# Three moves in a mixture-of-experts kernel: where the accumulators are loaded, where tokens are rounded, and which queue stores the first operands

## The chip, the cores and the metric

The kernel runs on one core of one Trainium2 chip. The metric is the device time of one execution in microseconds. Before the change it is 2171.66 us, the median of three runs that lie between 2169.94 and 2172.65 us.

## What is computed

4096 tokens of width 256 pass through eight experts and one shared expert, each a gated feed-forward layer with 1024 inner features. The experts' outputs are weighted per batch row, mixed with the shared one, and added to the input.

```python
g = einsum('bsd,edf->ebsf', h, Wg); u = einsum('bsd,edf->ebsf', h, Wu)
expert_outs = einsum('ebsf,efd->ebsd', silu(g) * u, Wd)
expert_output = einsum('be,ebsd->bsd', gating_probs, expert_outs)
shared = einsum('bsf,fd->bsd', silu(h @ Sg) * (h @ Su), Sd)
x = x + (1.0 - sg) * expert_output + sg * shared
```

## The kernel before

**Precision.** Everything is fp32, but the products run on TensorE in a rounded format (fp32r). So each operand is kept as a pair: "hi", the rounded value, and "lo", what is left of it. A product of pairs is three matmuls of 128x128 by 128x512 (lines 473 to 475 for gate and up, 484 to 486 and 532 to 534 for down). ScalarE (ACT) rounds, VectorE (DVE) subtracts to get the rest.

**Tiling.** The shared expert is handled as a ninth one, so there are NE = 9. The tokens form NP = 4 pairs of two tiles of 512. A group g is one expert with one pair, 36 groups in all; group 0 to 3 is the first expert, 4 to 7 the second, and so on. A group has NF = 8 units f, each of 128 inner features, so that n = 8g + f counts 288 units. Gate and up of both tiles of a unit together are a 2x2 block product, made with seven products instead of eight (Strassen's scheme), for which sums of weights (`stage`) and of tokens (`hsum`) are needed.

**A unit on the engines.** TensorE (PE) makes the seven products of unit n in four PSUM banks, with the down products of unit n - 2 between them. ACT copies the bank of the first product (`p1_copied`, line 744), the second intermediate (line 762), the seventh product (line 768), rounds the two hidden tiles of the unit before (line 665), and applies silu twice: for the first tile after product 2 (line 783), and for the second tile after product 3 (line 801). DVE adds the up part and multiplies. The next unit's copy at line 744 waits for the second silu, and PE's products 6 and 5 wait for the copies.

**Preparation of tokens.** During groups 0, 1 and 2 the tokens of the next group are made ready. At the steps of `HI_STEPS` ACT rounds up to three of the seven token operands in a unit, `hi_tokens(g + 1, f)`, after its second silu; DVE makes the rests at its unit's end. Each group's operands, 3584 KB, are then stored to `x_scratch` (`store_x`, unit 2 of the group, on ACT's queue), for the later experts read them from there.

**Preparation of weights.** In group 0 the raw weights of unit n + 1 are loaded by SP into one of two `stage` buffers (`load_raw`, three units ahead, once DVE is done with the buffer), rounded by ACT (`hi_raws`, then `hi_sums`), and the pair is stored by SP to `w_scratch` (`store_gu`). In groups 1 to 3 the second expert's weights follow: one slice at a time goes through one buffer `split`, whose hi and lo halves SP stores (`store_split`, 576 KB each). ACT may round slice k into `split` only when slice k - 1's hi half has been stored (`split_hi_stored`); DVE likewise with the lo half.

**The order on SP.** SP's program is one list written by unit n; each DMA waits in this list for its own semaphores, and everything behind it waits too. At n = 2 SP also copies tokens from DRAM to DRAM (`x_copy`, four DMAs). The accumulators of a group, 1024 KB (`out_acc`, two buffers by the parity of g), are stored at unit 3 of groups 1 to 3 (`store_acc(g - 1)`), and the buffer's next content is loaded at unit 4 of the same group (`load_acc(g + 1)`), which waits for that store. Groups 5 and later store at unit 0 and load at unit 2. POOL issues only the loads of gate and up weights (896 KB a unit), three units ahead.

Of the kernel before, what the change touches and what calls it, by code (L numbers as in the profile page):

```python
# [37 lines left out]
F32 = mybir.dt.float32  # L38
# [7 lines left out]
BX, BY, BZ, BV = range(4)  # L46
# [8 lines left out]
NX = 7  # L55
# [7 lines left out]
def moe_program(nc, x_dram, gating_dram, shared_dram, w_dram, d_dram, out_dram):  # L63
# [6 lines left out]
    NP = NT // 2  # L70
# [15 lines left out]
    with ExitStack() as ctx:  # L86
# [9 lines left out]
        xop = sb("xop", [P, 2, NX, 2, TB], F32R)  # L96
# [186 lines left out]
        COPIED = NP - 1  # L283
# [10 lines left out]
        def _(sp):  # L294
            def load_raw(k):
                if k >= 2:
                    sp.wait_ge(wlo_dve, lo_dve(k - 2))
                    if k - 2 < NF:
                        sp.wait_ge(wlo_raws, k - 1)
                        sp.wait_ge(dlo_first, k - 1)  # L300
                e, s = task(k)
                if s < 0:
                    sp.dma_start(stage[:, k % 2, 4 * P:8 * P], d_dram[e]).then_inc(raw_landed[k % 2], 16)
                else:
                    sp.dma_start(stage[:, k % 2, 4 * P:], w_dram[e, s]).then_inc(raw_landed[k % 2], 16)
# [61 lines left out]
            def load_x(g):  # L367
                sp.wait_ge(p_done[3], (g - 1) * NF)
                sp.wait_ge(x_stored[g % 2], 32)
                sp.dma_start(xop[:, g % 2].rearrange("p o h n -> p (o h n)").bitcast(F32), x_scratch[g % NP]).then_inc(x_landed[g % 2], 16)  # L370

            def store_acc(g):
                sp.wait_ge(acc_done[0], g + 1)
                sp.wait_ge(acc_done[1], g + 1)
                sp.dma_start(acc_scratch[g % NP], out_acc[:, g % 2].rearrange("p t k n -> p (t k n)")).then_inc(acc_stored[g % 2], 16)
# [6 lines left out]
            def load_acc(g):  # L382
                sp.wait_ge(acc_stored[g % 2], 16 * ((g - 2) // 2 + 1))
                if g < NP:
                    load_tokens(g, 0)
                    load_tokens(g, 1)
                else:
                    sp.dma_start(out_acc[:, g % 2].rearrange("p t k n -> p (t k n)"),
                                 acc_scratch[g % NP]).then_inc(acc_landed[g % 2], 32)
# [9 lines left out]
            for n in range(NU):  # L399
                g, f = divmod(n, NF)  # L400
                if n + 3 < NF:
                    load_raw(n + 3)
                if n == 2:
                    for j in range(2 * (NP - 2)):
                        sp.dma_start(x_copy[j // 2, j % 2], x_dram[j + 4]).then_inc(tokens_copied, 16)  # L405
                for k in raw_loads.get(n, ()):
                    load_raw(k)
                if 1 <= g < NP - 1 and f == 0:
                    load_whole(g + 1)
                if n < NF:  # L410
                    store_gu(n)
                if ("hi", n - 1) in prepared:
                    store_split(0, prepared["hi", n - 1])
                if ("lo", n - 1) in prepared:
                    store_split(1, prepared["lo", n - 1])

                m = n - 3
                if m >= 0 and m // NF % NP == NP - 1 and m // NF // NP + 1 < NE:
                    e = m // NF // NP + 1
                    if m % NF == 2:  # L420
                        load_ds(e)
                        load_dn(e, 0)
                        load_dn(e, 1)
                    if m % NF >= 2:
                        load_dn(e, m % NF)
                if f == 1 and NP <= g + 1 < NG:
                    load_x(g + 1)
                if f == 3 and 1 <= g <= COPIED:
                    store_acc(g - 1)
                if f == 4 and 2 <= g + 1 < COPIED + 2:  # L430
                    load_acc(g + 1)
                if f == 0 and COPIED + 2 <= g < NG:
                    if g - 2 < NG - NP:
                        store_acc(g - 2)
                    else:
                        store_out(g - 2)
                if f == 2 and COPIED + 2 <= g < NG:
                    if g - 2 < NG - NP:
                        load_acc(g)
                    else:  # L440
                        sp.wait_ge(stored, 32 * (g - 2 - (NG - NP) + 1))
                        sp.dma_start(out_acc[:, g % 2].rearrange("p t k n -> p (t k n)"),
                                     acc_scratch[g % NP]).then_inc(acc_landed[g % 2], 32)
                if f == 6 and g == NG - 1:
                    store_out(g - 1)
# [180 lines left out]
        def _(act):  # L626
# [19 lines left out]
            def hi_token(g, o):  # L646
                if o in SUM_ORDER:
                    act.wait_ge(t_done, 4 * g + SUM_ORDER.index(o) + 1)
                nc.scalar.copy(xop[:, g % 2, o, 0], whole(g, o)).then_inc(xhi_done, 1)  # L649

            def hi_tokens(g, f):
                for o in HI_STEPS[g > 1][f]:
                    hi_token(g, o)
# [81 lines left out]
            for n in range(NU + 1):  # L735
                m = n - 1
                g, f = divmod(n, NF)

                second, third, fourth = (FIRST <= g < END and f == i for i in (1, 2, 3))
                if n < NU:  # L740
                    act.wait_ge(p_done[1], n + 1)
                    if n > 0:
                        act.wait_ge(s2_done, n)
                    nc.scalar.copy(gu_ps[:, BY, :], gu_ps[:, BX, :]).then_inc(p1_copied, 1)  # L744
                    if n == 0:
                        hi_token(0, B21)
                        hi_token(0, T4)
                    if 0 < n < NF - 1:
                        hi_raws(n + 1)
                    if second:  # L750
                        round_operand(HB11, g)
                    if f == 2 and g > COPIED:
                        copy_sums(1, g - 1)
                    if third:
                        take_p1(g)
                    if fourth:
                        take_p156(g)
                        round_operand(HB22, g)
                    act.wait_ge(p_done[6], n + 1)
                    if n > 0:  # L760
                        act.wait_ge(u1_done, n)
                    nc.scalar.copy(gu_ps[:, BZ, :], gu_ps[:, BY, :]).then_inc(u_copied, 1)  # L762
                    if n == 0:
                        hi_token(0, B22)
                    if 0 < n < NF - 1:
                        hi_sums(n + 1)
                    act.wait_ge(p_done[7], n + 1)
                    nc.scalar.copy(p7_sb[:], gu_ps[:, BV, :]).then_inc(p7_copied, 1)
                    if n == 0:
                        hi_raws(1)  # L770
                if m >= 0 and not seven(m) and not fourth:
                    round_h(0, m)
                    round_h(1, m)
                if third:
                    round_operand(HT2, g)
                if fourth:
                    round_h(0, m)
                if f == 1 and g > COPIED:
                    copy_sums(0, g - 1)
                if n < NU:  # L780
                    act.wait_ge(p_done[2], n + 1)
                    h_free(0, n)
                    nc.scalar.activation(h1[:, n % 2], gu_ps[:, BX, :], ACT.Silu).then_inc(s1_done, 1)  # L783
                    if n == 0:
                        hi_sums(1)
                    if ("hi", n) in prepared:
                        hi_raws(prepared["hi", n])
                        hi_sums(prepared["hi", n])
                    if second:
                        round_operand(HT1, g)  # L790
                        round_operand(HB21, g)
                    if third:
                        round_operand(HT3, g)
                        round_operand(HT4, g)
                    if fourth:
                        act.wait_ge(p5_taken, g - FIRST + 1)
                        nc.scalar.copy(C22, total[:]).then_inc(total_copied, 1)
                        round_h(1, m)
                    act.wait_ge(p_done[3], n + 1)
                    h_free(1, n)  # L800
                    nc.scalar.activation(h2[:, n % 2], gu_ps[:, BY, :], ACT.Silu).then_inc(s2_done, 1)  # L801
                    if g + 1 < NP:
                        hi_tokens(g + 1, f)
                    if g < NP and f == 2:
                        store_x(g)

        @block.vector
# [335 lines left out]
```

## Time and profile before

| | before |
|---|---|
| median of three runs | 2171.66 us |
| profiled execution, own time | 2173.2 us |
| its span | 2171.4 us |
| PE busy | 2153.2 us (99%) |
| DVE busy | 1668.5 us (77%) |
| ACT busy | 1356.1 us (62%) |
| DMA | 281 GB/s mean |
| mean granted TensorE clock | 0.998 of full speed |

Busy time is the union of an engine's instructions; the span goes from the first to the last of them. PE is busy nearly throughout, so what counts is where it is not, and where its clock is lowered. The rows further down show such places. A row of the timeline gives the start, the duration, the engine, the line, the operation, and in brackets how long the engine had idled before it and what ended that.

### The profile page before, as it was taken

The page shows a single profiled execution, that of the slowest core. Times are in us where ns is not written, and L with a number is a line of the kernel's source. Part 1 is how long each engine was busy: PE and PEld are TensorE (multiplying, and loading weights), DVE is VectorE, ACT ScalarE, POOL GpSimd, SP SyncE. Part 2 cuts the span into 40 slices and gives each one's busy share as a digit, 9 for nine tenths or more (in the row PEclk, how much of TensorE's full clock was granted, in tenths as well). Part 3 has the DMA queues.
Part 4 walks back from the last instruction along what each step waited for, and adds up shares of the span by engine and source line. Part 5 has one row for each costly group of instructions (what it writes and reads, how often), then busy time and mean ns, then how long its engine had stood idle before and what let it go on. Part 6 is the DMA issues. An engine that isn't in the chain of part 4 may idle for free.

```text
span 2171.4 us, 29961 instructions
## 1 busy us (share of the span) xinstructions
PE 2153.2 (99%) x9435; PEld 1774.4 (82%) x9435; DVE 1668.5 (77%) x2739; ACT 1356.1 (62%) x2464; POOL 202.6 (9%) x284
## 2 busy tenths in 40 slices
PE   8999899999999999999999999999999999999999
PEld 6888788888888888888888888888888888888887
DVE  7877578877787778877778777777778778876667
ACT  6566456666666656666666666666666666665554
POOL 0100001010010001010010010010010010010010
PEclk9999999999999999999999999999999999999999
DMA  7788857788678967797788867886789768886542
GB/s 279 279 301 315 348 218 287 300 331 304 251 288 293 330 222 279 294 340 266 267 308 323 325 241 271 295 324 228 275 309 344 275 253 321 307 319 236 227 164 90
DMA packets 111884, 609.37 MB, mean 281 GB/s; under 512 B 11568, under 2 KB 27952, under 8 KB 98864
## 3 DMA queue, kind: packets, MB, share of 16 engines
q1 hardware_dynamic: 70688, 335.34, 39.8%
q0 software_dynamic: 40320, 256.92, 33.6%
q10 hardware_dynamic: 720, 15.20, 1.8%
q8 instruction: 77, 1.26, 0.2%
q14 instruction: 79, 0.65, 0.1%
HBM read 467.96 MB, written 141.56 MB: 281 GB/s over the span
## 4 chain that ended last, share of the span: by engine, by line
PE 95%; DMA 2%; DVE 1%; ACT 1%; issue 0%; SPq 0%; DVEq 0%; ACTq 0%
PE gu_ps L473 20%; PE gu_ps L475 20%; PE gu_ps L474 20%; PE down_ps L484 9%; PE down_ps L485 9%; PE down_ps L486 9%; PE down_ps L532 2%; PE down_ps L533 2%; PE down_ps L534 2%; DMA acc_scratch<-out_acc 1%; DMA stage<-w 1%; SPq L405 0%; ACT xop L649 0%; DMA w_scratch<-split 0%; ACT h L801 0%
## 5 line engine op out<-in xcount | busy, mean ns | idle before, releaser
L473 PE MATMUL gu_ps<-xop,gu_w 128*128 128x512 f32 x2016 | 787.7, 391 | 12.4 <-ACT gu_ps L744 6.9
L475 PE MATMUL gu_ps<-xop,gu_w 128*128 128x512 f32 x2016 | 785.8, 390 | 0.0
L474 PE MATMUL gu_ps<-xop,gu_w 128*128 128x512 f32 x2016 | 785.3, 390 | 0.0
L971 DVE TENSOR_TENSOR u<-p_sb,gu_ps 128x512 f32<-128x512 f32 x288 | 197.8, 687 | 393.2 <-PE gu_ps L475 391.6
L473 PEld LDWEIGHTS gu_ps<-xop,gu_w 128*128 128x128 f32 x2016 | 379.1, 188 | 98.6 <-ACT gu_ps L744 10.1
L985 DVE TENSOR_TENSOR h<-u,h 128x512 f32<-128x512 f32 x576 | 396.0, 690 | 82.2 <-ACT h L801 70.8
L475 PEld LDWEIGHTS gu_ps<-xop,gu_w 128*128 128x128 f32 x2016 | 379.0, 188 | 79.3
L474 PEld LDWEIGHTS gu_ps<-xop,gu_w 128*128 128x128 f32 x2016 | 379.2, 188 | 78.1
L801 ACT ACTIVATE h<-gu_ps 128x512 f32<-128x512 f32 x288 | 172.1, 598 | 402.2 <-PE gu_ps L475 402.2
L464 POOL DMA_DIRECT2D gu_w<-w_scratch x280 | 202.4, 723 | 1929.5 <-PE gu_ps L475 1709.7
L810 DVE TENSOR_TENSOR hop<-h,hop 128x512 fp32r<-128x512 f32 x545 | 373.8, 686 | 0.7 <-ACT hop L665 0.7
L762 ACT COPY gu_ps<-gu_ps 128x512 f32<-128x512 f32 x288 | 164.3, 570 | 310.9 <-PE gu_ps L475 309.5
L484 PE MATMUL down_ps<-hop,dn_w 128*128 128x512 f32 x904 | 352.7, 390 | 0.6 <-DVE hop L810 0.6
L486 PE MATMUL down_ps<-hop,dn_w 128*128 128x512 f32 x904 | 352.7, 390 | 0.0
L485 PE MATMUL down_ps<-hop,dn_w 128*128 128x512 f32 x904 | 352.6, 390 | 0.0
L665 ACT CAST hop<-h 128x512 fp32r<-128x512 f32 x452 | 263.6, 631 | 1.9 <-DVE h L985 1.8
L484 PEld LDWEIGHTS down_ps<-hop,dn_w 128*128 128x128 f32 x904 | 170.1, 188 | 36.6 <-DVE hop L810 1.0
L486 PEld LDWEIGHTS down_ps<-hop,dn_w 128*128 128x128 f32 x904 | 170.2, 188 | 35.5
L485 PEld LDWEIGHTS down_ps<-hop,dn_w 128*128 128x128 f32 x904 | 170.1, 188 | 35.5
L977 DVE TENSOR_TENSOR u<-p_sb,gu_ps 128x512 f32<-128x512 f32 x288 | 196.6, 683 | 0.0
L744 ACT COPY gu_ps<-gu_ps 128x512 f32<-128x512 f32 x288 | 164.5, 571 | 24.3 <-PE gu_ps L475 1.0
L783 ACT ACTIVATE h<-gu_ps 128x512 f32<-128x512 f32 x288 | 176.6, 613 | 0.6 <-PE gu_ps L475 0.6
(63 smaller groups left out, 1598.2 us busy)
## 6 DMA issues: line engine op xcount, KB each, us to landing
gu_w<-w_scratch POOLq DMA_DIRECT2D x280, 896.0 KB, 6.4
xop<-x_scratch SPq DMA_DIRECT2D x32, 3584.0 KB, 17.9
w_scratch<-split SPq DMA_DIRECT2D x128, 576.0 KB, 4.4
acc_scratch<-out_acc SPq DMA_DIRECT2D x32, 1024.0 KB, 6.3
out_acc<-acc_scratch SPq DMA_DIRECT2D x32, 1024.0 KB
stage<-w SPq DMA_DIRECT2D x72, 384.0 KB, 3.8
dn_w<-w_scratch SPq DMA_DIRECT2D x64, 256.0 KB, 7.7
x_scratch<-xop ACTq DMA_DIRECT2D x4, 3584.0 KB, 15.2
```

Of the source, the lines that this page charges most:

```text
L464: pool.dma_start(gu_w[:, n % 4].bitcast(F32), w_scratch[e % 2 * NF + s, :, :, :NGU * P]).then_inc(gu_landed[n % 4], 16)
L473: nc.tensor.matmul(out, gu_w[:, s, 0, c], xop[:, x, b, 0], start=first, stop=False, skip_group_check=True)
L474: nc.tensor.matmul(out, gu_w[:, s, 1, c], xop[:, x, b, 0], start=False, stop=False, skip_group_check=True)
L475: return nc.tensor.matmul(out, gu_w[:, s, 0, c], xop[:, x, b, 1], start=False, stop=True, skip_group_check=True)
L484: nc.tensor.matmul(out, dn_w[:, s, 0, c], h[:, 0], start=first, stop=False, skip_group_check=True)
L485: nc.tensor.matmul(out, dn_w[:, s, 1, c], h[:, 0], start=False, stop=False, skip_group_check=True)
L486: return nc.tensor.matmul(out, dn_w[:, s, 0, c], h[:, 1], start=False, stop=(s == NF - 1), skip_group_check=True)
L665: nc.scalar.copy(hop[:, 2 * (m % 2) + t, 0], h[:, m % 2]).then_inc(hhi_done[t], 1)
L810: nc.vector.tensor_tensor(dst, a, b, ALU.subtract).then_inc(done, 1)
L971: nc.vector.tensor_tensor(u2[:], p7_sb[:], gu_ps[:, BY, :], ALU.add).then_inc(u2_done, 1)
L977: nc.vector.tensor_tensor(u1[:], p7_sb[:], gu_ps[:, BZ, :], ALU.add).then_inc(u1_done, 1)
L985: nc.vector.tensor_tensor(h[:, n % 2], u[:], h[:, n % 2], ALU.mult).then_inc(h_done[t], 1)
```

## The change

It has four edits.

1. `load_acc` for groups 2, 3 and 4 moves in SP's list from unit 4 of the group before (n = 12, 20, 28) to unit 2 of the group itself (n = 18, 26, 34), seven units behind the store that it waits for.
2. `hi_tokens` moves on ACT from behind the second silu (line 801) to between the two silus.
3. The copy of the seventh product (line 768) moves in units 1 to 6 ahead of `hi_sums`.
4. The store of group 0's operands moves from ACT, unit 2, to SP at n = 1 (`store_x_first`), behind the load of raw weights 4. The stores of groups 1 to 3 stay on ACT.

```diff
+            def store_x_first():
+                sp.wait_ge(xlo_done, NX)
+                sp.dma_start(x_scratch[0], xop[:, 0].rearrange("p o h n -> p (o h n)").bitcast(F32)).then_inc(x_stored[0], 16)
@@ sync, for each n
                 if n + 3 < NF:
                     load_raw(n + 3)
+                if n == 1:
+                    store_x_first()
@@
-                if f == 4 and 2 <= g + 1 < COPIED + 2:
-                    load_acc(g + 1)
+                if f == 2 and 2 <= g < COPIED + 2:
+                    load_acc(g)
@@ scalar
+                    act.wait_ge(p_done[7], n + 1)
+                    nc.scalar.copy(p7_sb[:], gu_ps[:, BV, :]).then_inc(p7_copied, 1)
                     if 0 < n < NF - 1:
                         hi_sums(n + 1)
-                    act.wait_ge(p_done[7], n + 1)
-                    nc.scalar.copy(p7_sb[:], gu_ps[:, BV, :]).then_inc(p7_copied, 1)
@@
+                    if g + 1 < NP:
+                        hi_tokens(g + 1, f)
                     act.wait_ge(p_done[3], n + 1)
                     h_free(1, n)
                     nc.scalar.activation(h2[:, n % 2], gu_ps[:, BY, :], ACT.Silu).then_inc(s2_done, 1)
-                    if g + 1 < NP:
-                        hi_tokens(g + 1, f)
-                    if g < NP and f == 2:
+                    if 0 < g < NP and f == 2:
                         store_x(g)
```

On SP's queue in units 1 to 3 (`stage` are raw weights, `w_scratch<-gu_w` is `store_gu`, `x_copy` the copy of tokens):

```order
 L305 DMA stage<-w 128x768 [waits dlo_first,wlo_raws,wlo_dve]
+L374 DMA x_scratch<-xop 128x7168 [waits xlo_done]
 L321 DMA w_scratch<-gu_w 256x1x896 [waits wlo_dve,wlo_raws]
 L305 DMA stage<-w 128x768 [waits dlo_first,wlo_raws,wlo_dve]
-L405 DMA x_copy<-x_t 16x8192 x4
+L411 DMA x_copy<-x_t 16x8192 x4
 L321 DMA w_scratch<-gu_w 256x1x896 [waits wlo_dve,wlo_raws]
 L305 DMA stage<-w 128x768 [waits dlo_first,wlo_raws,wlo_dve]
```

The operands' store now stands ahead of raw weights 5 (third row of the loads and stores), the four copies and raw weights 6 (last row).

On SP's queue from n = 25 to n = 29, before (the last two are what stands at n = 28 and n = 29):

```order
L370 DMA xop<-x_scratch 128x7168 [waits x_stored0,p3_done]
L365 DMA w_scratch<-split 128x1152 [waits whi_done]
L305 DMA stage<-w 128x768 [waits wlo_dve]
L365 DMA w_scratch<-split 128x1152 [waits wlo_dve]
L375 DMA acc_scratch<-out_acc 128x2048 [waits acc_done1,acc_done0]
L388 DMA out_acc<-acc_scratch 128x2048 [waits acc_stored0]
L365 DMA w_scratch<-split 128x1152 [waits whi_done]
```

and now:

```order
L370 DMA xop<-x_scratch 128x7168 [waits x_stored0,p3_done]
L365 DMA w_scratch<-split 128x1152 [waits whi_done]
L308 DMA out_acc<-x_t 128x1024 [waits acc_stored1]
L308 DMA out_acc<-x_t 128x1024
L305 DMA stage<-w 128x768 [waits wlo_dve]
L365 DMA w_scratch<-split 128x1152 [waits wlo_dve]
L379 DMA acc_scratch<-out_acc 128x2048 [waits acc_done1,acc_done0]
L365 DMA w_scratch<-split 128x1152 [waits whi_done]
```

The load of the accumulators of group 4 has left the place between their store and the next hi half; the loads of group 3's (two DMAs) have come in behind the hi half of n = 25.

On ACT in unit 6, before:

```order
L783 ACTIVATE h<-gu_ps 128x512 [waits hlo_done0,p2_done]
L801 ACTIVATE h<-gu_ps 128x512 [waits hlo_done1,p3_done]
L649 CAST xop<-hsum 128x512 [waits t_done]
L649 CAST xop<-out_acc 128x512 x2
L744 COPY gu_ps<-gu_ps 128x512 [waits s2_done,p1_done]
```

and now:

```order
L789 ACTIVATE h<-gu_ps 128x512 [waits hlo_done0,p2_done]
L655 CAST xop<-hsum 128x512 [waits t_done]
L655 CAST xop<-out_acc 128x512 x2
L809 ACTIVATE h<-gu_ps 128x512 [waits hlo_done1,p3_done]
L750 COPY gu_ps<-gu_ps 128x512 [waits s2_done,p1_done]
```

The three casts of tokens have moved ahead of the second silu, and the copy for the next unit follows that silu directly.

## Rows read from the trace of the kernel before

**Rows 1.** Waits of PE, whole span: engine, line, waited for: us, times, longest.
```profile
PE gu_ps L473 <- ACT gu_ps L744: 6.9, 7, 2.9
PE gu_ps L473 <- ACT gu_ps L762: 2.8, 1, 2.8
...
PE gu_ps L473 <- DVE u L971: 1.0, 2, 0.9
```

**Rows 2.** Stretches: us, PE, PEld, DVE, ACT, POOL busy, PEclk, DMA share, GB/s.
```profile
25.00:30.00 5.00, 5.00 (x24) 4.12 (x23) 4.33 (x11) 4.17 (x9) 0.00 (x0) 1.00 0.64 249
30.00:35.00 5.00, 5.00 (x24) 4.14 (x23) 4.97 (x12) 2.71 (x7) 0.00 (x0) 1.00 0.80 229
...
55.00:60.00 5.00, 5.00 (x16) 3.92 (x16) 3.77 (x7) 2.17 (x6) 0.84 (x1) 0.68 1.02 418
```

**Rows 3.** Order of time, ACT, 40 to 75 us.
```profile
40.71 0.51 ACT L633 CAST gu_w<-stage 128x384 fp32r<-128x384 f32 x1
...
47.69 0.59 ACT L744 COPY gu_ps<-gu_ps 128x512 f32<-128x512 f32 x1
52.16 0.51 ACT L633 CAST gu_w<-stage 128x384 fp32r<-128x384 f32 x1 [3.88 <-DMA stage<-w]
...
59.87 0.59 ACT L744 COPY gu_ps<-gu_ps 128x512 f32<-128x512 f32 x1
...
66.38 0.60 ACT L801 ACTIVATE h<-gu_ps 128x512 f32<-128x512 f32 x1 [1.38 <-PE gu_ps L475]
...
68.43 0.59 ACT L744 COPY gu_ps<-gu_ps 128x512 f32<-128x512 f32 x1
```

**Rows 4.** Order of time, SP's queue, 20 to 30 us.
```profile
23.63 0.33 SPq L305 DMA_DIRECT2D stage<-w  x1
```

**Rows 5.** DMA issues, 30 to 33 us: KB each, us to landing.
```profile
x_scratch<-xop ACTq DMA_DIRECT2D x1, 3584.0 KB, 17.4
```

**Rows 6.** Chain of waits, 30 to 75 us: start, us, what.
```profile
38.00 14.14 DMA stage<-w
```

**Rows 7.** Order of time, ACT, 89 to 155 us.
```profile
90.54 0.57 ACT L744 COPY gu_ps<-gu_ps 128x512 f32<-128x512 f32 x1
...
119.90 0.60 ACT L801 ACTIVATE h<-gu_ps 128x512 f32<-128x512 f32 x1 [2.18 <-PE gu_ps L475]
...
121.42 0.59 ACT L744 COPY gu_ps<-gu_ps 128x512 f32<-128x512 f32 x1
...
151.48 0.57 ACT L744 COPY gu_ps<-gu_ps 128x512 f32<-128x512 f32 x1
```

**Rows 8.** Order of time, ACT, 219 to 268 us.
```profile
219.86 0.57 ACT L744 COPY gu_ps<-gu_ps 128x512 f32<-128x512 f32 x1
...
227.34 0.57 ACT L744 COPY gu_ps<-gu_ps 128x512 f32<-128x512 f32 x1
...
236.58 0.72 ACT L639 CAST split<-stage 128x640 fp32r<-128x640 f32 x1 [4.59 <-issue]
...
238.41 0.57 ACT L744 COPY gu_ps<-gu_ps 128x512 f32<-128x512 f32 x1
...
247.12 0.57 ACT L744 COPY gu_ps<-gu_ps 128x512 f32<-128x512 f32 x1
...
256.18 0.72 ACT L639 CAST split<-stage 128x640 fp32r<-128x640 f32 x1 [4.42 <-issue]
...
258.01 0.57 ACT L744 COPY gu_ps<-gu_ps 128x512 f32<-128x512 f32 x1
...
266.71 0.57 ACT L744 COPY gu_ps<-gu_ps 128x512 f32<-128x512 f32 x1
```

**Rows 9.** DMA issues, 210.5 to 211 us.
```profile
w_scratch<-split SPq DMA_DIRECT2D x1, 576.0 KB, 25.5
```

**Rows 10.** Chain of waits, 195 to 262 us.
```profile
223.93 22.68 DMA acc_scratch<-out_acc
...
247.07 4.19 DMA w_scratch<-split
```

## The prediction

> **What bounds the kernel now.** I began with the waits of TensorE (PE) over the whole span [rows 1]. Against a span of 2171.4 us they are few: 6.9 us in seven waits for ACT's copy at line 744, one of 2.8 us for the copy at line 762, and 1.0 us for DVE's sum at line 971. So the middle and the end of the program offer nothing here; what the change can win lies in groups 0 to 3. There the second view is ACT's order of time. Its copy at line 744 opens every unit, so the distance of two such copies is the length of a unit: undisturbed it is 7.48 us (219.86 to 227.34) [rows 8]. Longer ones mark the losses:
>
> - Unit 5: 47.69 to 59.87 [rows 3], 12.18 us, 4.70 too long.
> - Unit 6: 59.87 to 68.43 [rows 3], 8.56 us, 1.08 too long.
> - Units 10 to 17: 90.54 to 151.48 [rows 7], 60.94 us for eight units, 1.10 too long. Group 2 does the same work on tokens again, and I count it alike.
> - Units 28 and 29: 227.34 to 247.12 [rows 8], 19.78 us, 4.82 too long.
> - Units 30 and 31: 247.12 to 266.71 [rows 8], 19.59 us, 4.63 too long.
>
> A long wait costs twice. In the stretch from 55 to 60 us, behind the wait of 2.8 us, the granted clock is 0.68 on average, between the two levels 1.2 and 2.4 GHz [rows 2]; PE had stood still just before. That is why unit 5 loses 4.70 us although PE waited 2.8 us. PE's wait is also shorter than ACT's: ACT waited 3.88 us there [rows 3] and 4.59 us in unit 28 [rows 8], where the longest wait of PE at line 744 is 2.9 us [rows 1]. So ACT can be 1.1 to 1.7 us late before PE feels it.
>
> The third view, the chain of waits, gives the causes. Unit 5: raw weights 6, asked for at 38.00, take 14.14 us [rows 6], and ACT gets them at 52.16 [rows 3]. Units 30 and 31: the store of the accumulators takes 22.68 us from 223.93 to 246.61, SP stands before the load that waits for it, and only at 247.07 comes the hi half of slice 15 [rows 10]; ACT may round slice 16 when that is stored, at 256.18, 4.42 us late [rows 8]. Units 28 and 29: the hi half of slice 14, put in the queue at about 210.7, lands 25.5 us later, at 236.2 [rows 9], and ACT goes on at 236.58 [rows 8].
>
> **Edit 1, accumulators called later.** It removes SP's stand of about 22 us. Once ACT has rounded slice 15 (from 236.58 on), its hi half can be issued at about 238.5 and not at 247.07. It then lands behind everything that is ahead of it in SP's queue. Before, the store of the accumulators, last in line, landed at 246.61 [rows 10]. Now the queue holds 1024 KB more (the load of group 3's accumulators, moved from n = 20 to n = 26) and the hi half, 576 KB: together 1.64 MB, at 418 GB/s, which the engines moved when full [rows 2], 3.9 us. It lands at 250.5. ACT needs it at 251.76 (256.18 less 4.42). A load of POOL is issued near 247 as well and takes its part of the engines, so up to 2 us more are possible, still inside ACT's 1.1 to 1.7 us of freedom. Gain 4.0 of the 4.63 us; bounds 0 (the half lands as late as before) and 4.63. The moves from n = 12 to 18 and 28 to 34 cover no wait of PE; I count them at nothing, covered by seven units between the load and its use; without this cover an accumulate on DVE would be late.
>
> The wait in units 28 and 29 I leave as it is: the added load stands behind slice 14's hi half in the same queue. Bounds: 0, and the price of the last rival.
>
> **Edit 2, tokens between the silus.** The number of casts is the same. Before, in a unit with two casts, they stand between the second silu (119.90) and the next unit's copy (121.42) [rows 7], 1.52 us, where without casts 0.68 us pass; PE waits for that copy. Now they stand in the gap before the second silu, where ACT idles 2.18 us in such a unit [rows 7]; two casts of about 0.5 us fit in. Gain 1.10 us in group 1 and as much in group 2. In unit 6, three casts (about 1.55 us) meet an idle time of 1.38 us [rows 3]: silu is some 0.2 us late, and I take 0.7 us of the 1.08. Sum 2.9 us; bounds 1.1 (only the waits of PE outside the large ones, 6.9 less twice 2.9, and nothing of unit 6) and 3.3. The rest of DVE's work keeps its place, since each cast's sum was made a unit before.
>
> **Edit 3, the seventh product's copy first.** It frees DVE's sum at line 971 earlier in units 1 to 6. PE waits 1.0 us for that sum in all [rows 1]; DVE is itself busy just before it, so I take 0.4; bounds 0 and 1.0.
>
> **Edit 4, the first operands stored by SP.** The store of 3584 KB goes right behind raw weights 4, issued at 23.63 [rows 4]; before it was issued by ACT after the second silu of unit 2, and landed 17.4 us later [rows 5]. From 25 to 35 us the DMA engines were busy 0.64 and 0.80 [rows 2]: 1.8 and 1.0 us of them were free, with a little before 25 us about 3.1 us. The store now fills these, so that the rest, raw weights 6 last, comes 3.1 us earlier: 52.14 less 3.1 is 49.0. ACT asks for them at 48.28 (52.16 less 3.88), and 0.7 us late is within its freedom. Gain: 4.3 of 4.70 us; bounds 0 and 4.7.
>
> What is late next? Raw weights 5 now wait behind the store: 384 + 3584 + 896 + 384 KB, 5.37 MB from 23.63 on. At 418 GB/s, with some 2 us of latency, they land at 38.5, and ACT needs them at 40.71 [rows 3]. At the 286 GB/s that the row of 30 to 35 us makes (229 by 0.80) it would be 44.4, 3.7 us late, which is the price of unit 5 over again. I take the first, since SP's queue has no rival for the engines then.
>
> **The sum.** 4.0 + 2.9 + 0.4 + 4.3 = 11.6 us. Against the profiled execution's 2173.2 us (1.8 us around its span) that is 2161.6; the median lies 1.5 us lower: 2160.1 us.
>
> The page "DMA: Bandwidth & Descriptors" of the Trainium skill (Queues, rings and completion order) says that each DMA engine takes turns between the queues with work, and serves one queue's descriptors in their order. The 25.5 us of slice 14's hi half, with an operands' store and POOL's loads beside it [rows 9], agree with turns between queues.
>
> **The rivals.**
>
> - R1, the queue doesn't matter. The engines are the same, the store is only the same work in another place, and unit 5 keeps its 4.3 us, or raw weights 5 take over its wait. For it: the engines are at 1.02 from 55 us on [rows 2]. Against: they had time free from 25 to 35 us. It gives 2160.1 + 4.3 = 2164.4. The same page (Issuing engines are not separate DMA queues) says that all DMAs share the engines whoever issues them, and that another issuer only saves issue time; by it alone R1 would hold.
> - R2, the hi half of slice 15 is still late, because the moved load and POOL's loads take the 8.6 us won at its issue. For it: a hi half once took 25.5 us [rows 9]. Against: the operands' store that ran beside that one has landed by then. It gives 2164.1.
> - R3, both: only edits 2 and 3 pay. 2160.1 + 8.3 = 2168.4, within 0.2% of before.
> - R4, slower. The load of group 3's accumulators is served beside slice 14's hi half and not behind it. That half, 576 KB, took from about 225 (when the operands' load ahead of it had landed) to 236.2, 11 us. With 1024 KB before it at the same pace, 1.8 times that, it is 20 us later; slice 15's half then is late too. 2160.1 + 20 + 4.0 is 2184. It decides if ACT's wait in unit 28 grows beyond 8 us over the 4.59 [rows 8]. Against: one queue has served its transfers in their order wherever I could see it.
>
> **How the numbers follow.** Chances: forecast 0.62, R1 0.13, R2 0.10, R3 0.10, R4 0.05. The forecast's own bounds are 2157 (all edits at their best, 4.63 + 3.3 + 1.0 + 4.7 = 13.6 us, which gives 2158.1, and 1 us for the spread of the runs) and 2163 (edits 2 and 3 at their lower bounds, 2.2 us less, and 0.7 us of spread). The range, 2157 to 2167.5, adds R1 and R2 and leaves out R3, R4. A measurement can tell 0.2%, 4.3 us, from no change: faster means below 2167.3, and that is the forecast, R1 and R2, 0.85; same is R3, 0.10; slower R4, 0.05.
>
> **What would show each step.** Unit 5: ACT's line for the raw casts without a wait of over 1 us for raw weights, a granted clock of 1.00 from 50 to 60 us, and no new wait at raw weights 5 near 40 us. Edit 2: line 750 about 0.7 us behind line 809 in all units with tokens, and eight units of group 1 in 59.8 us. Edit 1: no chain over the store of the accumulators, slice 15's half issued about 2 us after it was rounded, no wait of ACT in unit 30; the wait of unit 28 still 4.6 us. Steady groups unchanged, 7.48 us a unit. The prediction is wrong if a new wait of PE over 2 us stands anywhere in groups 0 to 4, above all in unit 4 or 28, or if unit 5 or 30 still shows a lowered clock.

## The result, and the profile after

The changed kernel takes 2160.01 us (median of six runs, 2159.12 to 2160.55). The kernel before, beside it, took 2171.8 us (2169.94 to 2172.65). The ratio is 0.9946, with a 95% interval of 0.9933 to 0.9958, so it is faster by 0.42 to 0.67%. The profiled execution of the changed kernel took 2160.46 us with a span of 2158.6 us, 12.7 us less than the one profiled before (2173.2 us).

Most lines of the changed kernel on PE, DVE and ACT are numbered six higher: the copy that opens a unit is now line 750, a token's cast 655, the casts of raw weights 639 (group 0) and 645. The second silu, which two moved lines now precede, was 801 and is 809.

The waits of PE over the whole span, in the changed kernel (engine, line, waited for: us in total, times, longest):

```profile
PE gu_ps L479 <- ACT gu_ps L750: 3.1, 1, 3.1
PE gu_ps L577 <- DVE xop L1004: 1.5, 1, 1.5
PE gu_ps L479 <- DVE xop L816: 1.2, 1, 1.2
PE down_ps L490 <- DVE hop L816: 0.6, 1, 0.6
PE gu_ps L479 <- DVE u L977: 0.5, 2, 0.3
```

Against [rows 1]: seven waits for the opening copy have become one (3.1 us, in unit 28), the wait of 2.8 us for ACT's second copy is gone, and that for DVE's sum has halved.

ACT in order of time, changed kernel (start, us, what, and in brackets the idle time before it and what ended that), in and around unit 5 (46.80) and unit 6 (54.47):

```profile
39.80 0.52 ACT L639 CAST gu_w<-stage 128x384 fp32r<-128x384 f32 x1
...
46.80 0.57 ACT L750 COPY gu_ps<-gu_ps 128x512 f32<-128x512 f32 x1
48.67 0.51 ACT L639 CAST gu_w<-stage 128x384 fp32r<-128x384 f32 x1 [1.30 <-DMA stage<-w]
...
54.47 0.57 ACT L750 COPY gu_ps<-gu_ps 128x512 f32<-128x512 f32 x1
...
59.56 0.60 ACT L655 CAST xop<-hsum 128x512 fp32r<-128x512 f32 x1
60.06 1.14 ACT L655 CAST xop<-out_acc 128x512 fp32r<-128x512 f32 x2
61.26 0.60 ACT L809 ACTIVATE h<-gu_ps 128x512 f32<-128x512 f32 x1
61.95 0.57 ACT L750 COPY gu_ps<-gu_ps 128x512 f32<-128x512 f32 x1
```

Unit 5 lasts 7.67 us, not 12.18 [rows 3]; ACT's wait for raw weights 6 has fallen from 3.88 to 1.30 us. Unit 6 lasts 7.48 us, not 8.56. Its three casts stand ahead of the silu, which follows them with no idle time, and the next unit's copy comes 0.69 us behind it.

The DMA issues of the changed kernel for raw weights 5 (issued at 29.75) and raw weights 6 (issued at 37.23), with KB and us to landing:

```profile
stage<-w SPq DMA_DIRECT2D x1, 384.0 KB, 9.4
...
stage<-w SPq DMA_DIRECT2D x1, 384.0 KB, 11.4
```

Raw weights 5, which now stand behind the operands' store, land at 39.2, just before ACT takes them at 39.80. Raw weights 6 land at 48.6. Three stretches of the changed kernel show why (columns as in [rows 2]):

```profile
25.00:30.00 5.00, 5.00 (x23) 4.14 (x23) 4.31 (x11) 3.77 (x8) 0.00 (x0) 1.00 1.03 429
...
50.00:55.00 5.00, 5.00 (x23) 4.11 (x23) 4.47 (x9) 4.18 (x9) 0.40 (x1) 1.00 1.03 421
55.00:60.00 5.00, 5.00 (x24) 4.14 (x23) 4.69 (x12) 4.27 (x10) 1.16 (x2) 1.00 1.06 369
```

The DMA engines are full from 25 us on, where they were busy 0.64 before. With no long wait of PE here, the granted clock from 55 to 60 us is 1.00, where it was 0.68 [rows 2].

ACT in a unit with two casts, changed kernel:

```profile
111.35 0.63 ACT L655 CAST xop<-hsum 128x512 fp32r<-128x512 f32 x1
111.86 0.64 ACT L655 CAST xop<-xop 128x512 fp32r<-128x512 f32 x1
113.62 0.60 ACT L809 ACTIVATE h<-gu_ps 128x512 f32<-128x512 f32 x1 [1.12 <-PE gu_ps L481]
114.31 0.57 ACT L750 COPY gu_ps<-gu_ps 128x512 f32<-128x512 f32 x1
```

The casts sit in the gap, which still has 1.12 us left of its 2.18 [rows 7]. From the silu to the copy it is 0.69 us, not 1.52. Every unit from 6 to 27 now lasts 7.48 us.

The stretch around units 28 to 31 of the changed kernel, first SP's queue, where slice 14's hi half is the store at 202.39 and slice 15's that at 229.78:

```profile
202.39 0.32 SPq L365 DMA_DIRECT2D w_scratch<-split  x1
202.76 0.90 SPq L308 DMA_DIRECT2D out_acc<-x_t  x2
214.68 0.33 SPq L305 DMA_DIRECT2D stage<-w  x1
215.06 0.47 SPq L365 DMA_DIRECT2D w_scratch<-split  x1
215.62 0.44 SPq L379 DMA_DIRECT2D acc_scratch<-out_acc  x1
229.78 0.32 SPq L365 DMA_DIRECT2D w_scratch<-split  x1
```

then ACT, with the copies that open units 28, 29, 30 and 31 and the casts of slices 15 and 16:

```profile
219.03 0.57 ACT L750 COPY gu_ps<-gu_ps 128x512 f32<-128x512 f32 x1
...
228.51 0.72 ACT L645 CAST split<-stage 128x640 fp32r<-128x640 f32 x1 [4.84 <-issue]
...
230.34 0.57 ACT L750 COPY gu_ps<-gu_ps 128x512 f32<-128x512 f32 x1
...
239.05 0.57 ACT L750 COPY gu_ps<-gu_ps 128x512 f32<-128x512 f32 x1
...
243.58 0.74 ACT L645 CAST split<-stage 128x640 fp32r<-128x640 f32 x1
...
246.53 0.57 ACT L750 COPY gu_ps<-gu_ps 128x512 f32<-128x512 f32 x1
```

Units 28 and 29 take 20.02 us, 5.06 too long (4.82 before, [rows 8]): unit 28 lasts 11.31 us, and unit 29 8.71 us. Units 30 and 31 take 14.96 us and lose nothing, where they lost 4.63. Slice 15's half now leaves as soon as ACT has made it.

### The profile page after: what moved, and what is told of

It reads as the page before. It is cut to its first block, busy times and chain, and to the rows that moved or that the text cites. A ratio compares the mean times of both kernels' runs of the same rounds, so it can differ in the third digit from the quotient of the medians.

```text
span 2158.6 us, 29961 instructions
## 1 busy us (share of the span) xinstructions
PE 2147.6 (99%) x9435; PEld 1772.6 (82%) x9435; DVE 1667.5 (77%) x2739; ACT 1357.0 (63%) x2464; POOL 202.7 (9%) x284
## 3 DMA queue, kind: packets, MB, share of 16 engines
q10 hardware_dynamic: 576, 11.53, 1.4%
## 4 chain that ended last, share of the span: by engine, by line
PE 97%; DMA 1%; DVE 1%; issue 0%; ACT 0%; DVEq 0%; ACTq 0%
PE gu_ps L479 21%; PE gu_ps L481 21%; PE gu_ps L480 21%; PE down_ps L492 9%; PE down_ps L490 9%; PE down_ps L491 9%; PE down_ps L538 2%; PE down_ps L539 2%; PE down_ps L540 2%; DMA w_scratch<-split 1%; DMA stage<-w 0%; DVE gu_w L816 0%; DVE stage L816 0%; DVE xop L816 0%; DVE hsum L816 0%
```

## The experiments

All times are medians; the interval is that of the ratio to the kernel before. Four runs took one edit each, on top of the kernel before; the diffs are the four parts of the change. Beside them the kernel before had a median of 2170.28 us (2167.79 to 2174.42).

**Edit 1 alone.** The `load_acc` lines only.

```diff
-                if f == 4 and 2 <= g + 1 < COPIED + 2:
-                    load_acc(g + 1)
+                if f == 2 and 2 <= g < COPIED + 2:
+                    load_acc(g)
```

> Only edit 1 (the accumulators' loads called later); the rest is the kernel before. The theory: units 30 and 31 lose nothing any more (4.6 us in the trace), units 28 and 29 keep their 4.8 us, unit 5 its 4.7 us; the median is 4.2 to 4.7 us below before. The rival that the moved load of group 3's accumulators lands on the crowded stretch: units 28 to 31 together still lose over 7 us, the gain is under 2.5 us.

Measured: 2168.52 us, ratio 0.9994 (0.9984 to 1.0003), 1.8 us less and not clear of nothing. In its trace units 30 and 31 lose nothing, as expected. Units 28 and 29 lose 5.66 us, 0.84 more than in the first trace, unit 5 4.90. So the place is right, but the size is not: the median shows less than half of the expected 4.2 to 4.7 us, and even the far end of its interval is 3.5 us. By its gain alone (under 2.5 us) the rival would hold; by the loss of units 28 to 31 (5.66 us, not over 7) it does not.

**Edit 2 alone.** `hi_tokens` ahead of the second silu.

> Only edit 2 (tokens rounded between the silus). The theory: groups 1 and 2 shorter by 1.1 us each and unit 6 by 0.7 to 1.1, 2.9 to 3.3 us in all; units 5, 28 to 31 as before. The rival that the casts in front of the second silu make that late instead: gain under 1.5 us.

Measured: 2168.0 us, ratio 0.9990 (0.9981 to 1.0000), 2.3 us less. In the trace units 8 to 27 last 7.48 us each, unit 7 7.37 and unit 6 7.59. So the gains of groups 1, 2 and unit 6 are there (1.1, 1.1 and 1.0 us). But unit 5 loses 5.15 us, 0.45 more: ACT arrives earlier at raw weights that land at the same time. And units 30 and 31 lose 2.10 us, not 4.63, though the edit is not about them.

**Edit 3 alone.** The seventh product's copy ahead of `hi_sums`.

> Only edit 3 (the seventh product's copy ahead of the sums in units 1 to 6). The theory: unit 1 is shorter by 0.4 to 0.5 us since DVE's sum at line 971 no longer waits for that copy, nothing else moves; 0.5 us in the trace, hardly visible in the median. The rival that it is worth nothing alone, since unit 5's wait for raw weights takes it back: the copy that opens unit 6 stands at the same time as before, 0.0 us.

Measured: 2171.23 us, ratio 1.0003 (0.9994 to 1.0013). Unit 1 lasts 6.11 us in the trace, not 6.61: 0.5 us. Before the copy of unit 6 has come, 0.3 of them are left; the rest went into unit 5's wait (4.10 us of ACT). In the median nothing can be seen. That nothing else moves was wrong: units 28 and 29 lose 7.16 us in this trace, units 30 and 31 nothing.

**Edit 4 alone.** `store_x_first` on SP.

> Only edit 4 (the first operands stored by SP at unit 1). The theory: ACT's wait for raw weights 6 shrinks from 3.9 to about 1.3 us, unit 5 loses at most 0.4 us and the clock stays at full speed from 50 to 60 us; gain 4.3 to 4.5 us. The rival that the order of the queues doesn't matter, since all run on the same engines: unit 5 loses over 3 us, gain under 1.5 us.

Measured: 2167.02 us, ratio 0.9984 (0.9974 to 0.9993), 3.3 us less. ACT waits 1.51 us for raw weights 6; unit 5 lasts 8.20 us and loses 0.72, not 4.70, a little more than the 0.4 expected. The rival is out: unit 5 gains 4.0 us against the first trace, and the clock is 1.00 from 50 to 60 us.

Four more started from the changed kernel. It did not run beside them; the kernel before did, with a median of 2171.11 us (thirteen runs, 2168.40 to 2173.30), and it took 2171.27 us beside the last four. Against its 2171.8 us beside the changed kernel this leaves some 0.7 us of doubt in every difference from the changed kernel's 2160.01.

**The first operands stored by ACT, equally early.** The same start, another queue.

```diff
-                if n == 1:
-                    store_x_first()
@@ scalar, behind the second silu
+                    if n == 1:
+                        store_x(0)
```

> The changed kernel, but the first operands are stored by ACT on its own queue after the second silu of unit 1 (about 24 us), as early as SP does it. It tells the earlier start apart from the queue. If the free time of the engines from 24 us on is all: raw weights 6 land at about 48.7 as in the changed kernel, unit 5 loses under 0.4 us, the same time within 0.3 us. If standing in one queue with the raw weights matters (large packets of another queue slow SP's small ones): raw weights 4 or 5 land later beside it but the total is the same by 38 us, so a difference would show only as a wait of ACT at raw weights 5 near 39.8.

Measured: 2161.83 us, ratio 0.9961 (0.9949 to 0.9974). The store is issued at 23.51, raw weights 6 at 37.40. They land at 48.91, and unit 5 loses 0.38 us (0.19 in the changed kernel, and 0 to 0.41 in the five later kernels with SP's early store). So the queue does not matter to unit 5. The same time within 0.3 us did not come: the median is 1.8 us higher, with intervals that overlap. In the trace units 28 and 29 lose 6.14 us, 1.1 more, in a part of the program that the edit leaves alone.

**The first operands stored by SP, but later.** The same queue, another start.

```diff
-                if n == 1:
+                if n == 2:
                     store_x_first()
```

> The changed kernel, but SP stores the first operands at unit 2, behind raw weights 5 and ahead of the copy of tokens (about 30 us), six us later than the changed kernel. If the earlier start is what pays: raw weights 6 land 3 us or more later, near 52, ACT waits over 3 us in unit 5, the gain of edit 4 (4.5 us) is gone. If the one queue is what pays: unit 5 loses under 1 us, as in the changed kernel.

Measured: 2164.97 us, ratio 0.9972 (0.9962 to 0.9982). The store is issued at 30.24. The chain of waits and two stretches of this kernel:

```profile
38.84 12.30 DMA stage<-w
```

```profile
25.00:30.00 5.00, 5.00 (x24) 4.14 (x23) 4.31 (x11) 3.88 (x9) 0.00 (x0) 1.00 0.55 215
...
50.00:55.00 5.00, 2.75 (x8) 2.01 (x7) 2.60 (x8) 3.84 (x9) 0.00 (x0) 0.73 1.03 420
```

Raw weights 6 land at 51.14, ACT waits 3.68 us, unit 5 lasts 11.53 us and the clock falls again. From 25 to 30 us the engines are at 0.55, idle time that the changed kernel fills. This settles edit 4: it pays by its start, 8.3 us before the old one (23.45 against 31.72), and not by its queue.

**Group 3's operands stored four units later.** It asks what is left in unit 28.

```diff
-                    if 0 < g < NP and f == 2:
+                    if 0 < g < NP and f == (6 if g == NP - 1 else 2):
                         store_x(g)
```

> The changed kernel, but ACT stores group 3's operands in its unit 6 (n = 30) and not in unit 2 (n = 26). The theory of what is left in units 28 and 29: that store, on ACT's queue, takes turns with SP's queue, so that slice 14's hi half lands 25 us late. Then the wait of ACT in unit 28 (4.8 us) is gone and the kernel is 4.5 to 5.1 us faster than the changed one, about 2155 us. The rival, that the half is late because the operands' load of 3584 KB stands ahead of it in its own queue: the wait shrinks by less than half.

Measured: 2155.38 us (2155.22 to 2155.70), ratio 0.9932 (0.9919 to 0.9944), 4.6 us below the changed kernel's 2160.01. Slice 14's hi half in the changed kernel (issued at 202.39) and in this one (202.32):

```profile
w_scratch<-split SPq DMA_DIRECT2D x1, 576.0 KB, 26.1
...
w_scratch<-split SPq DMA_DIRECT2D x1, 576.0 KB, 16.9
```

and the three stretches of this one from 210 to 240 us:

```profile
210.00:220.00 10.00, 10.00 (x46) 8.29 (x45) 9.00 (x16) 4.95 (x9) 1.45 (x2) 1.00 0.98 387
220.00:230.00 10.00, 10.00 (x46) 8.29 (x45) 3.78 (x6) 6.45 (x13) 0.72 (x1) 1.00 1.02 418
230.00:240.00 10.00, 10.00 (x46) 8.28 (x45) 8.03 (x16) 5.99 (x12) 0.72 (x1) 1.00 0.94 350
```

The half lands after 16.9 us, not 26.1, PE is busy without a gap, and all units from 3 to 33 last 7.48 us. The operands' store beside it is the cause of the wait in unit 28. The load of 3584 KB ahead of it is still there, in front of a half that lands in 16.9 us, and nobody waits for it. The DMA engines are no emptier for it: their share is 0.94 to 1.02 in these rows, and 1.05 from 240 to 250 us, where the store now runs (issued at 240.71). It pays because no engine on PE's path waits there for what runs beside it.

**Group 3's operands stored by SP, at the old unit.**

```diff
+                if n == (NP - 1) * NF + 2:
+                    sp.wait_ge(xlo_done, NX * NP)
+                    sp.dma_start(x_scratch[NP - 1], xop[:, 1]...).then_inc(x_stored[1], 16)
@@ scalar
-                    if 0 < g < NP and f == 2:
+                    if 0 < g < NP - 1 and f == 2:
```

> The changed kernel, but group 3's operands are stored by SP at n = 26, behind the hi half of slice 14 and the accumulators' load, and no more by ACT. The bytes are the same and as early. If turns between queues are what slows the hi half: the wait of ACT in unit 28 is gone, and since 3584 KB now stand ahead of slice 15's hi half, ACT may wait 0 to 3 us in unit 30; 2155 to 2159 us. If the engines are simply full: ACT still waits about 4.8 us in unit 28.

Measured: 2160.49 us (2158.92 to 2161.48), ratio 0.9955 (0.9942 to 0.9967). Slice 14's half lands after 16.0 us and unit 28 loses nothing. But slice 15's half now stands behind the store and takes 18.9 us, where the changed kernel's takes 12.9:

```profile
w_scratch<-split SPq DMA_DIRECT2D x1, 576.0 KB, 16.0
...
w_scratch<-split SPq DMA_DIRECT2D x1, 576.0 KB, 18.9
```

ACT waits 5.17 us in unit 30, more than the 3 us that I expected at most, and units 30 and 31 lose 3.76. So the store delays slice 15's half when it stands ahead of it in one queue (18.9 us against 12.9), and slice 14's half when it runs beside it in another (26.1 us against 16.9). Only the later start (the run before this one) left PE without a wait.

The last four asked for the size of edit 1.

**The kernel before once more.** No edit.

> The kernel before once more, with a profile of its own. Its profiled execution of 2173.2 us lies near the top of its runs (2167.8 to 2174.4), and no edit alone brought what that trace had it lose. The theory: units 28 to 31, which lost 9.45 us in that trace, vary from run to run with how the transfers meet; here they lose 6.5 to 8.5 us and the profiled run takes 2170 to 2172 us, all other units within 0.3 us of the first trace. The rival: the loss is a fixed one, 9.2 to 9.7 us again.

Measured: 2170.45 us (2168.97 to 2171.59), ratio 0.9997 (0.9988 to 1.0006). Its profiled execution took 2171.0 us. ACT at slices 15 and 16, to be set beside [rows 8]:

```profile
233.76 0.73 ACT L639 CAST split<-stage 128x640 fp32r<-128x640 f32 x1 [3.54 <-issue]
...
253.94 0.72 ACT L639 CAST split<-stage 128x640 fp32r<-128x640 f32 x1 [6.58 <-issue]
```

Units 28 and 29 lose 2.17 us, units 30 and 31 6.80: 8.97 together, between my two bounds and clear of neither. The parts moved by more than 2 us against the first trace, the sum by 0.5. Unit 5, too, is shorter, 10.55 us and not 12.18, though ACT waits 3.87 us as before; so the other units did not stay within 0.3 us. The stretch behind that wait, in this trace:

```profile
55.00:60.00 5.00, 5.00 (x24) 4.12 (x23) 5.00 (x10) 3.39 (x8) 0.84 (x1) 1.00 1.03 415
```

It has 24 matmuls at a granted clock of 1.00, where the first trace has 16 at 0.68 [rows 2]. PE had stood for 2.8 us in both. The same wait was followed by a fall of the clock in one execution and not in the other, and that is 1.6 us. It is so in unit 29 too: 8.71 us in the first trace, with a clock of 0.75 from 240 to 245 us, and 7.12 us in this one, with 1.00. So 1.6 of the 2.65 us between the two losses of units 28 and 29 are the clock's.

**The changed kernel without edit 1.**

```diff
-                if f == 2 and 2 <= g < COPIED + 2:
-                    load_acc(g)
+                if f == 4 and 2 <= g + 1 < COPIED + 2:
+                    load_acc(g + 1)
```

> The changed kernel without edit 1 (the accumulators' loads where they were before). If edit 1 is worth what the forecast took: units 30 and 31 lose 4 to 4.6 us, about 2164.3 us. If it is worth less, as the first comparison with it alone had it (1.8 us): units 28 to 31 lose 7 us together against about 5.1 in the changed kernel, 2161.5 to 2162.5 us.

Measured: 2164.38 us (2163.58 to 2165.49), ratio 0.9966 (0.9953 to 0.9978), 4.4 us above the changed kernel. Its chain of waits:

```profile
215.99 21.61 DMA acc_scratch<-out_acc
237.62 0.38 SPq L392
...
238.05 2.52 DMA w_scratch<-split
...
241.07 6.24 issue
```

SP stands 21.6 us before the accumulators' load, as in [rows 10], slice 15's half leaves at 238.05, and ACT waits 6.24 us. Units 28 and 29 lose 2.47 us, units 30 and 31 6.45.

**Only the load of group 4's accumulators moved.** Those of groups 2 and 3 at their old units.

```diff
-                if f == 2 and 2 <= g < COPIED + 2:
-                    load_acc(g)
+                if f == 4 and 2 <= g + 1 < COPIED + 1:
+                    load_acc(g + 1)
+                if f == 2 and g == COPIED + 1:
+                    load_acc(g)
```

> The changed kernel with only the load of group 4's accumulators moved; those of groups 2 and 3 stay at units 12 and 20. The theory: SP's stand at unit 28 is all that edit 1 removes, and the load of group 3's accumulators behind slice 14's hi half costs nothing: the same time as the changed kernel within 1 us, ACT's wait in unit 28 4.5 to 6 us. The last rival (that load is served beside the hi half and delays it): ACT's wait in unit 28 is shorter by 2 us or more and so is the time.

Measured: 2159.3 us (2157.63 to 2162.08), ratio 0.9944 (0.9931 to 0.9958), 0.7 us from the changed kernel with a wide spread. ACT waits 5.07 us in unit 28; units 28 and 29 lose 3.67 us, units 30 and 31 nothing. One of the three moves carries edit 1. The load of group 3's accumulators does not delay slice 14's half: without that move ACT waits 5.07 us, not less than the 4.84 of the changed kernel, and unit 28 lasts 11.54 us against 11.31. The smaller loss of the pair lies in unit 29, 7.09 us against 8.71, and that is the clock. From 230 to 235 us, first the changed kernel, then this one:

```profile
230.00:235.00 5.00, 4.04 (x12) 3.25 (x13) 0.69 (x1) 3.53 (x7) 0.00 (x0) 0.72 1.01 407
...
230.00:235.00 5.00, 3.28 (x14) 2.74 (x15) 0.91 (x2) 3.86 (x8) 0.00 (x0) 1.00 1.02 424
```

PE had stood for 3.1 us in the changed kernel and for 3.4 us in this one; the clock fell behind the shorter wait.

**Group 3's operands late, and edit 1 undone.**

> Group 3's operands stored late (as in the run e7) and edit 1 undone: SP again stands before the load of group 4's accumulators at unit 28. The theory: the store it waits for is short now that no operands' store runs beside it, so that SP goes on before ACT has rounded slice 15 or soon after, and edit 1 is worth under 1 us here: 2155 to 2156.5 us. The rival: SP's stand costs by itself, ACT waits over 2 us in unit 30, 2157.5 us or more.

Measured: 2155.39 us (2154.93 to 2155.90), ratio 0.9924 (0.9912 to 0.9937): the same as with edit 1 (2155.38). SP goes on at 228.76, 12.9 us after it issued the accumulators' store (215.87), and slice 15's half leaves at 229.20; ACT takes slice 16 at 238.77 without a wait. So edit 1 shows no worth once the operands' store is out of this stretch.

**Units 28 to 31 over all traces.** What these four units lose together, in us, each from the copies that open units 28 and 32, less 29.92:

| accumulators' load at | losses of 28 and 29, of 30 and 31 |
|---|---|
| unit 28 | 4.82 + 4.63; 2.17 + 6.80; 2.47 + 6.45; 4.83 + 2.10; 7.16 + 0; 7.09 + 0.36 |
| unit 34 | 5.06; 5.66; 6.14; 6.29; 3.67 (each + 0) |

The first row is before, before again, the changed kernel without edit 1, and edits 2, 3 and 4 alone; the second is the changed kernel, edit 1 alone, the two with another first store, and only group 4's load moved. The means are 8.15 and 5.36. In the first row a long wait in unit 28 goes with a short one in unit 30. This fits a landing of the accumulators' store that does not wait for PE: SP stands 21.5 to 23.3 us before the load in all six, and an ACT that is late in unit 28 comes later to it. That reading is argued from six traces, not tested by itself. Part of the scatter is again the clock: behind a wait the second unit of a pair lasts 8.4 us or more where the clock fell, and 7.1 us where it stayed at 1.00 (unit 29 in before again, in the changed kernel without edit 1 and with only group 4's load moved; unit 31 in edits 2 and 4 alone).

## Why the prediction was right, and where it was not

The median was forecast at 2160.1 us and is 2160.01. The steps, against the two profiled executions:

- Unit 5: forecast 4.3 us, found 4.5 (12.18 to 7.67). Raw weights 6 were put at 49.0 and landed at 48.6; raw weights 5 at 38.5 and landed at 39.2, 0.6 us ahead of ACT. The trade of idle engine time for an earlier landing held, and the two other stores of the first operands showed that it is the start and not the queue. The rule of the Trainium skill that a DMA's issuer gives no engines of its own ("DMA: Bandwidth & Descriptors", Issuing engines are not separate DMA queues) held too, with 48.9 against 48.6 us for the landing; my rival R1 wrongly took it to mean that unit 5 keeps its loss.
- Tokens: forecast 2.9, found 3.2 us (1.10 and 1.06 in groups 1 and 2, 1.08 in unit 6). I had left 0.4 us in unit 6 for a late silu. It was late by less than PE's freedom, and unit 6 lasts 7.48 us. The list of long units was not complete: units 3 and 4 were 0.33 us too long before (7.79 and 7.50) and units 7 and 8 as much too short (7.44 and 7.19). All four now last 7.48 us, so the sum is the same.
- The seventh product's copy: forecast 0.4, found 0.5 us (6.61 to 6.11).
- Accumulators: forecast 4.0, found 4.63 in units 30 and 31, less 0.24 more loss in units 28 and 29. Slice 15's half had to land before 243.58 and landed at 242.7 (229.78 plus 12.9), 0.9 us to spare; the forecast had 1.3.
- The wait in unit 28 stayed, 4.84 us of ACT after 4.59.

Together 4.5 + 3.2 + 0.5 + 4.4 = 12.6 us, and the two executions differ by 12.7. The forecast of 11.6 was 1.1 us low there. That the median agrees within 0.1 us is luck: the forecast put the median 1.5 us below the profiled execution, which fits before (1.4) but not the changed kernel (0.45), and these 1.1 us cancel the others.

The step that is weakest is the size of edit 1. I read 4.63 us from one trace as if it were a fixed price. Over the traces the four units lose 2.8 us less on the mean with the edit, its median alone is 1.8 us, and on top of the other three it is 4.4. And it hangs on another store: with group 3's operands stored late, edit 1 is worth nothing. The term of unit 5 has the same weakness, as 1.6 of its 4.70 us are a fall of the clock that the second trace of before doesn't have. So "a long wait costs twice" held in some traces and not in others, also in units 28 to 31.

Whether the prices of single edits add, the runs do not show. Their medians give 1.8 + 2.3 - 1.0 + 3.3 = 6.4 us against 11.8 for all. But each has an interval of about 2 us on either side, and all four are counted from one median of before: from 2171.8 us in place of 2170.28 they would give 12.4. Edits 2 and 3 alone lose up to 0.45 us to raw weights that land at a fixed time; that coupling is shown, and it is small.

R2, R3 and R4 did not come. R4's mechanism, a load served beside the half that is ahead of it, would have shown 8 us more in unit 28. The run with only group 4's load moved bears this out: unit 28 is no shorter where group 3's load does not stand behind the half (11.54 us, against 11.31).

## What to carry to other kernels

When the busiest engine has no gaps in its steady part, look for the few long units at the start and follow each to the transfer that came late; then ask what else is in flight there, in the same queue and in the others, and move bytes to where the DMA engines have time or to where nobody waits for what runs beside them. Here two such moves, the first operands' store 8.3 us earlier, into a stretch at 0.64, and group 3's store four units later, into a full one that nobody waits in, brought 4.5 us in the trace and 4.6 us in the median. Another queue for the same bytes changed nothing in unit 5, and moved the wait of unit 28 to unit 30. Price a wait by several traces of the same kernel before trusting a tenth of a percent: its parts shifted by 2 us between two executions that differed by 2.

## What the runs showed that I had not expected

One moved store makes the best kernel of the series, 2155.38 us, and makes edit 1 superfluous (2155.39 without it). Its five runs lie within 0.5 us of each other, and those without edit 1 within 1.0, while thirteen runs of the kernel before beside them lie within 4.9 (2168.40 to 2173.30): with the long waits of PE gone, the spread went too. And the clock is likely a part of that spread, as behind equal waits (2.8 us of PE) it was 0.68 from 55 to 60 us in one trace of the kernel before and 1.00 in the other. What decides it, these runs do not show.
